# Decay and input factor of a gated recurrence from a rough exponential and one Newton step, in place of a VectorE reciprocal

## What was changed

The reciprocal of 1+q is replaced. ScalarE makes a rough value r = 1 + exp(-2 y) (two Exp instructions of 128x512, one Identity of 128x1024), which is 2/(1+q) up to the accuracy of the tables; VectorE does one Newton step, n = (1+q) r and -(4-n) r, in two instructions of 128x1024. The square root moves from slot 0 to slot 1, behind the exponential, and is scaled so that the signs and factors come out (the tanh of the input gate is negated for the same reason). The product with the root moves from slot 4 to slot 3, the magnitude on ScalarE from slot 5 to slot 4. The turns' difference and the root are kept in rg in place of rb and rd.

```diff
-                def denominator():
-                    act.wait_ge(sg["root_ready"], a + 1)
-                    A(rc[:, :, :], rc[:, :, :], ACT.Identity, bias=1.0).then_inc(sg["q1_ready"], 1)
+                def rough_inverse():
+                    for g in range(NG):
+                        last = A(rd[:, g, :], rb[:, g, :], ACT.Exp, scale=sp4[:, g:g + 1], bias=sp4[:, g:g + 1])
+                    last.then_inc(sg["rough_made"], 1)
+                    act.wait_ge(sg["rough_made"], a + 1)
+                    A(rd[:, :, :], rd[:, :, :], ACT.Identity, bias=1.0).then_inc(sg["rough_ready"], 1)
                 def root():
                     act.wait_ge(sg["q_ready"], NG * (a + 1))
-                    A(rd[:, :, :], rc[:, :, :], ACT.Sqrt).then_inc(sg["root_ready"], 1)
+                    act.wait_ge(sg["phase_wrapped"], NG * B * (a + 1))
+                    A(rg, rc[:, :, :], ACT.Sqrt, scale=1.0 / 16).then_inc(sg["root_ready"], 1)
...
-                    act.wait_ge(sg["gain_ready"], a + 1)
-                    A(rc[:, :, :], rc[:, :, :], ACT.Identity, scale=2.0, bias=mone[:, :]).then_inc(sg["mag_ready"], 1)
+                    act.wait_ge(sg["inv_ready"], a + 1)
+                    A(rc[:, :, :], rd[:, :, :], ACT.Identity, scale=-0.5, bias=mone[:, :]).then_inc(sg["mag_ready"], 1)
...
-                    if a2 and hm == 0:
+                    if a2 and hm == 1:
+                        rough_inverse()
                         root()
-                    if a2 and hm == 1:
-                        denominator()
...
-                    if a2 and hm == 5:
+                    if a2 and hm == 4:
                         magnitude()
...
-                def invert(n):
-                    dve.wait_ge(sg["q1_ready"], a + 1)
-                    g, bb = seg[n]
-                    V.reciprocal(rc[:, g, cols(bb)], rc[:, g, cols(bb)]).then_inc(sg["inv_ready"], 1)
+                def nearness():
+                    dve.wait_ge(sg["rough_ready"], a + 1)
+                    dve.wait_ge(sg["root_ready"], a + 1)
+                    V.scalar_tensor_tensor(rc[:, :, :], rc[:, :, :], 1.0, rd[:, :, :], ALU.add, ALU.mult)\
+                     .then_inc(sg["near_made"], 1)
+                def invert():
+                    dve.wait_ge(sg["near_made"], a + 1)
+                    V.scalar_tensor_tensor(rd[:, :, :], rc[:, :, :], 4.0, rd[:, :, :], ALU.subtract, ALU.mult)\
+                     .then_inc(sg["inv_ready"], 1)
...
-                    V.scalar_tensor_tensor(ra[:, :, :], ra[:, :, :], 1.0, rd[:, :, :], ALU.add, ALU.mult)\
+                    V.scalar_tensor_tensor(ra[:, :, :], ra[:, :, :], 1.0, rg, ALU.subtract, ALU.mult)\
...
                         if hm == 2:
-                            invert(0)
-                            invert(1)
+                            nearness()
                         if hm == 3:
-                            invert(2)
-                            invert(3)
+                            invert()
+                            root_gain()
                         if hm == 4:
-                            root_gain()
                             gain()
```

More of the change, by code:

```diff
@@ L78, in adaln_block @@
         sp2 = sb("sp2", [P, NG], f32)
+        sp4 = sb("sp4", [P, NG], f32)
         turn = sb("turn", [P, NG], f32)
@@ L149, in adaln_block @@
             "g_done", "g_free",
-            "turns_ready", "q_ready", "root_ready", "q1_ready", "phase_summed", "phase_rounded", "turns_off",
-            "phase_wrapped", "phase_ready", "half_made", "sin_ready", "halfsq_ready", "cos_ready", "inv_ready",
+            "turns_ready", "q_ready", "root_ready", "rough_ready", "phase_summed", "phase_rounded", "turns_off",
+            "phase_wrapped", "phase_ready", "half_made", "sin_ready", "halfsq_ready", "cos_ready", "rough_made", "near_made",
+            "inv_ready",
             "root_gain", "gain_ready", "mag_ready", "vr_ready", "vi_ready", "ur_cos", "ui_cos", "ur_sin", "ui_sin",
@@ L613, in e3 @@
                         act.wait_ge(sg["row_made"], 2)
-                        act.wait_ge(sg["sp_made"], 3)
+                        act.wait_ge(sg["sp_made"], 5)
                     p0, g = 64 * (kt % 2), kt // 2
-                    A(ra[p0:p0 + 64, g, :], PX[kt % 2][0:64, :], ACT.Tanh, scale=0.5 * UNSCALE,
+                    A(ra[p0:p0 + 64, g, :], PX[kt % 2][0:64, :], ACT.Tanh, scale=-0.5 * UNSCALE,
                       bias=bgc[0:64, kt:kt + 1])
@@ L628, in decay @@
                             .then_inc(sg["q_ready"], 1)
+                def rough_inverse():
[4 more added lines that the diff above has]
+                    A(rd[:, :, :], rd[:, :, :], ACT.Identity, bias=1.0).then_inc(sg["rough_ready"], 1)
                 def root():
                     act.wait_ge(sg["q_ready"], NG * (a + 1))
-                    A(rd[:, :, :], rc[:, :, :], ACT.Sqrt).then_inc(sg["root_ready"], 1)
-                def denominator():
-                    act.wait_ge(sg["root_ready"], a + 1)
-                    A(rc[:, :, :], rc[:, :, :], ACT.Identity, bias=1.0).then_inc(sg["q1_ready"], 1)
+                    act.wait_ge(sg["phase_wrapped"], NG * B * (a + 1))
+                    A(rg, rc[:, :, :], ACT.Sqrt, scale=1.0 / 16).then_inc(sg["root_ready"], 1)
                 def sines():
                     act.wait_ge(sg["phase_ready"], a + 1)
+                    act.wait_ge(sg["rough_ready"], a + 1)
                     A(rb[:, :, :], rf, ACT.Sin, scale=TWO_PI / 2).then_inc(sg["half_made"], 1)
@@ L840, in softplus @@
                 V.tensor_scalar(turn[:, :], turn[:, :], 0.5 / TWO_PI, None, ALU.mult).then_inc(sg["sp_made"], 1)
-                V.tensor_scalar(bgc[:, :], bgc[:, :], 0.5, None, ALU.mult).then_inc(sg["sp_made"], 1)
+                for p0, half in ((0, -0.5), (64, 0.5)):
+                    V.tensor_scalar(bgc[p0:p0 + 64, :], bgc[p0:p0 + 64, :], half, None, ALU.mult).then_inc(sg["sp_made"], 1)
+                dve.wait_ge(sg["sp_made"], 1)
+                V.tensor_scalar(sp4[:, :], sp2[:, :], -2.0, None, ALU.mult).then_inc(sg["sp_made"], 1)
             def set_up(hm):
@@ L969, in sum_phase @@
                     dve.wait_ge(sg["phase_rounded"], b + 1)
-                    dve.wait_ge(sg["q_ready"], NG * (b + 1))
-                    V.tensor_tensor(by_seg(rb[:, :, :]), phase, ph[:, :, 0:SEQ], ALU.subtract)\
+                    V.tensor_tensor(by_seg(rg), phase, ph[:, :, 0:SEQ], ALU.subtract)\
                      .then_inc(sg["turns_off"], 1)
@@ L976, in wrap_phase @@
                     for g, bb in seg:
-                        V.tensor_tensor_scan(ph[:, g * B + bb, 1:SEQ + 1], rf[:, g, cols(bb)], rb[:, g, cols(bb)], 0.0,
+                        V.tensor_tensor_scan(ph[:, g * B + bb, 1:SEQ + 1], rf[:, g, cols(bb)], rg[:, g, cols(bb)], 0.0,
                                              ALU.add, ALU.subtract).then_inc(sg["phase_wrapped"], 1)
@@ L997, in gain @@
                     dve.wait_ge(sg["root_gain"], a + 1)
-                    dve.wait_ge(sg["inv_ready"], len(seg) * (a + 1))
-                    V.tensor_tensor(ra[:, :, :], ra[:, :, :], rc[:, :, :], ALU.mult).then_inc(sg["gain_ready"], 1)
+                    dve.wait_ge(sg["inv_ready"], a + 1)
+                    V.tensor_tensor(ra[:, :, :], ra[:, :, :], rd[:, :, :], ALU.mult).then_inc(sg["gain_ready"], 1)
                     dve.wait_ge(sg["gain_ready"], a + 1)
@@ L1010, in rotate_in @@
                         dve.wait_ge(sg["vr_ready"], a + 1)
+                        dve.wait_ge(sg["mag_ready"], a + 1)
                         V.tensor_tensor(rd[:, :, :], rb[:, :, :], xr, ALU.mult).then_inc(sg["ur_cos"], 1)
```

## The program it belongs to

```python
gate_x = sigmoid(block_diag_linear(x_h, Wg_x, bg_x))
gate_a = sigmoid(block_diag_linear(x_h, Wg_a, bg_a))
log_a = -8.0 * gate_a * softplus(a_real_param)
log_a_imag = a_imag_param * gate_a
mag = exp(log_a)
a_re, a_im = mag * cos(log_a_imag), mag * sin(log_a_imag)
xr, xi = gate_x * x_h[..., :Dh], gate_x * x_h[..., Dh:]
norm = sqrt(1.0 - exp(2.0 * log_a))
xr, xi = norm * xr, norm * xi
hr, hi = associative_scan(complex multiply-add, (a_re, a_im, xr, xi), axis=1)
```

## Baseline

| what | before |
| --- | --- |
| median of three executions | 2227.35 us (2227.13 to 2227.73) |
| span of the profiled execution | 2223.9 us |
| PE busy | 1958.7 us (88%), 9058 instructions |
| DVE busy | 1779.8 us (80%), 2751 instructions |
| ACT busy | 1141.6 us (51%), 1818 instructions |
| POOL busy | 855.3 us (38%), 472 instructions |
| chain that ended last | PE 39%, DVE 34%, issue 13%, ACT 11%, POOL 1% |

### Its profile

The page is one execution under the profiler, slowest core; times in us unless marked ns, Lnnn a source line. Parts: engine busy times, 40 slices in busy tenths (PEclk is TensorE's granted clock), DMA queues, the critical chain, the costliest instruction groups (busy, mean ns, idle before and its releaser), DMA issues.

```text
span 2223.9 us, 27933 instructions
## 1 busy us (share of the span) xinstructions
PE 1958.7 (88%) x9058; PEld 1073.8 (48%) x9058; DVE 1779.8 (80%) x2751; ACT 1141.6 (51%) x1818; POOL 855.3 (38%) x472
## 2 busy tenths in 40 slices
PE   6551799999899989999998989999998999999998
PEld 4431345545454545545454545445454545445454
DVE  6869796987979696987879696987879696988842
ACT  5574645546363645546363645546363645446342
POOL 3334242443525252433425162534425162534432
PEclk9565899999999999999999999999999999999999
DMA  6321000101000010101010010001010010000000
GB/s 219 120 62 38 19 19 1 39 20 38 19 34 23 19 38 0 38 19 38 19 38 19 19 38 9 29 19 38 19 38 19 19 38 19 19 19 20 20 20 19
DMA packets 47208, 71.94 MB, mean 32 GB/s; under 512 B 6209, under 2 KB 14401, under 8 KB 47170
## 3 DMA queue, kind: packets, MB, share of 16 engines
q1 hardware_dynamic: 47170, 71.46, 9.3%
HBM read 54.67 MB, written 16.78 MB: 32 GB/s over the span
## 4 chain that ended last, share of the span: by engine, by line
PE 39%; DVE 34%; issue 13%; ACT 11%; POOL 1%; DVEq 1%; SPq 0%; ACTq 0%; DMA 0%; POOLq 0%
PE PU L443 8%; PE PG L443 8%; PE Y L453 8%; PE PX L385 7%; PE PX L308 6%; DVE hb L1079 4%; DVE hr L1084 3%; DVE rfg L1029 3%; ACT ev L574 3%; DVE ra L1017 2%; DVE ph L965 2%; DVE xs L1054 2%; ACT hid L688 2%; DVE ph L977 2%; DVE h L947 1%
## 5 line engine op out<-in xcount | busy, mean ns | idle before, releaser
L1218 POOL TENSOR_TENSOR hid<-hid 128x512 f32<-128x512 f32 x240 | 410.2, 1709 | 884.4 <-ACT hid L701 884.4
L443 PE MATMUL PU<-h,wgu 128*128 128x512 f16 x2048 | 498.0, 387 | 99.8 <-DVE hb L1079 99.8
L453 PE MATMUL Y<-wpr,hr 128*128 128x512 f32 x2048 | 568.1, 420 | 0.0
L443 PE MATMUL PG<-h,wgu 128*128 128x512 f16 x2048 | 491.1, 381 | 4.9 <-DVE h L947 2.5
L695 ACT ACTIVATE hr<-hb 128x512 fp32r<-128x512 f32 x256 | 160.9, 628 | 624.3 <-DVE hb L1079 624.0
L453 PEld LDWEIGHTS Y<-wpr,hr 128*128 128x128 f32 x2048 | 387.5, 190 | 104.6 <-issue 2.7
L443 PEld LDWEIGHTS PU<-h,wgu 128*128 128x128 bf16 x2048 | 195.3, 99 | 366.5 <-DVE hb L1079 145.8
L443 PEld LDWEIGHTS PG<-h,wgu 128*128 128x128 bf16 x2048 | 179.3, 98 | 261.6 <-issue 53.5
L1079 DVE SCALAR_TENSOR_TENSOR hb<-PU,hid 128x512 f32<-128x512 f32 x256 | 175.0, 684 | 157.9 <-PE PU L443 149.7
L1084 DVE TENSOR_TENSOR hr<-hb,hr 128x512 fp32r<-128x512 f32 x256 | 219.7, 858 | 62.1 <-ACT hr L695 60.6
L688 ACT ACTIVATE hid<-PG 128x512 f32<-128x512 f32 x256 | 150.2, 587 | 215.8 <-PE PG L443 215.7
(11 more groups left out here) (162 smaller groups left out, 2708.1 us busy)
## 6 DMA issues: line engine op xcount, KB each, us to landing
z<-in_L_attn_x_dram SPq DMA_DIRECT2D x32, 512.0 KB, 4.0
x1n<-in_L_attn_x_dram SPq DMA_DIRECT2D x32, 512.0 KB, 3.9
out_dram<-x1c SPq DMA_DIRECT2D x32, 512.0 KB, 2.8
x1c<-in_L_ffn_w_gate_up_dram SPq DMA_DIRECT2D x32, 256.0 KB, 3.6
x1c<-in_L_ffn_w_proj_dram SPq DMA_DIRECT2D x16, 256.0 KB, 3.1
x1n<-in_L_wmod_dram SPq DMA_DIRECT2D x3, 1024.0 KB, 5.2
xri<-in_L_wmod_dram SPq DMA_DIRECT2D x3, 1024.0 KB, 6.2
rfg<-in_L_attn_W_in_dram SPq DMA_DIRECT2D x1, 1024.0 KB, 8.5
```

The lines of the kernel that those rows point to most:

```text
L443: last = mm(bank[:, :], wgu[:, k, up * H + hm * P:up * H + (hm + 1) * P], h2[:, p, k, :], start=k == p == 0, stop=k == KD - 1 and p == 1)
L453: last = mm(Y[j][:, :], hr[:, hm % 4, p, j * P:(j + 1) * P], wpr[:, hm, :], start=hm == p == 0, stop=hm == HM - 1 and p == 1)
L1218: G.tensor_tensor(ssum[:, :], ssum[:, :], sq[:, :], ALU.add).then_inc(sg["sum_done"], 1)
```

## Timing with the edit

Change in run time: +0.58%.

The changed kernel takes 2240.82 us (median of 4 executions, 2239.59 to 2242.08) against 2227.54 us for the kernel before in the same session. The ratio is 1.0058 with a 95% interval of 1.0044 to 1.0073: slower by 13.3 us, where a gain of 19.5 us was forecast. The profiled execution spans 2237.8 us (before: 2223.9).

A forecast was written before the change was run, and what follows sets the result against it. TensorE and VectorE were taken to pace a pass in turn. A gain of 1.1 us in each of 15 passes, 16.5 us, plus about 3 us in the weight preparation made 2227.35 - 19.5, about 2208 us, range 2194 to 2221.

The forecast's parts named there:

- VectorE's time falls by 4.4 us in a pass, most of it where VectorE had time: Slots 2 and 3: four reciprocals of 1.72 us become two instructions of 1.22 us; most of the saving falls in slack.
- The root's product leaves slot 4, and what counts is its 1.2 us: Slot 4: the 1.22 us product moves into the reciprocals' room; at most slot 7's 2.60 us wait can come back.
- A little more comes where VectorE and GpSimd get less in each other's way: Each pass: less mutual hindrance of VectorE and GpSimd lifts the expected gain from 0.9 to 1.1 us.
- ScalarE's silu ends 20.1 us into the pass, and the gate matmuls of slot 3 slip by 0.8 us, half of it absorbed: Slots 1 to 3: ScalarE's longer queue delays the silu; TensorE slips about 0.8 us, half absorbed before VectorE limits again.
- The first recurrence, during the weight preparation, gives 3 us: Weight preparation, once: VectorE works there without pause, so about 3 us of the 4.4 us saved are gained.
- The way to a slower kernel that the prediction named: ScalarE's queue in slot 1 holds up slots 2 and 3 by 2 us a pass: about 2242 us; slower: 0.09.
- the 1.1 us of the forecast: Gain expected in each of 15 repeated passes, 16.5 us: product less slip 0.9 us, plus less VectorE and GpSimd hindrance.

The follow-up runs named there:

- ScalarE's part alone: The changed kernel with VectorE's four reciprocals and its product with the root put back in their old slots: 2235.46 us, against 2226.73 before.
- VectorE's part alone: The kernel before with two two-operand instructions replacing the four reciprocals and the root's product in slot 3, ScalarE untouched: 2232.15 us, against 2226.73 before.

## Review

### Why the prediction failed

The main cause: the instructions that replaced the reciprocals have two operands in SBUF, and beside such work VectorE and GpSimd stall each other. With the new instructions exchanged for one-operand instructions of nearly the same length, all else as changed, the kernel took 2215.4 and 2216.7 us instead of 2240.8, and its repeated pass 123.5 us instead of 125.1. With only the instruction in slot 2 left at two operands the pass was still 125.0 us. The second part of the outcome is ScalarE's longer queue, which costs 8.7 us when it is the only thing changed, nearly all of it once, before the second chunk's pass.

The Trainium skill has the rule, on the page "SBUF — State Buffer", section "SBUF: two separate sides": a VectorE instruction with two SBUF inputs and a GpSimd instruction that reads SBUF take a shared port pair as an exclusive lock, and the one that comes second is blocked until the first is done. The traces agree: the subtraction of slot 5 takes 2.65 us in place of 0.68 and ends 0.5 us after GpSimd's rotation, and GpSimd's two additions take 4.02 us in place of 2.96 while VectorE's new 1.22 us instruction runs.

Point by point:

- "VectorE's time falls by 4.4 us in a pass, most of it where VectorE had time." Right in kind: the reciprocals' 107.3 us in total became 43.1, 4.0 us in a pass. But stalls lengthened other VectorE instructions, the short subtraction of the hidden tile by 34.8 us in total, and VectorE's busy time fell by only 37.9 us, 2.4 in a pass.
- "The root's product leaves slot 4, and what counts is its 1.2 us." Right in the net, but not alone. From the hidden tile of slot 4 to that of slot 5 VectorE took 4.67 us instead of 8.00; 2.0 of these 3.3 us are a multiplication (1.23 us instead of 2.17) and a subtraction (1.76 instead of 2.86) that stalled less beside GpSimd. From slot 5 to slot 6 it took 10.29 us instead of 8.10, as the next subtraction stalled for 2.65 us instead of 0.68. The stall had moved on by a slot, and what was left of the gain, 1.1 us, is about the product's 1.2.
- "A little more comes where VectorE and GpSimd get less in each other's way." This is the step that failed, with its sign. The new instructions were priced by their own time, like the product with the root, and what they would do to GpSimd was put at nothing. A reciprocal of 1.7 us has one operand: its shortest and longest were 1.69 and 1.75 us, and GpSimd's two additions beside the first of them took 2.96 us. The two-operand instruction of 1.22 us in slot 2 held those additions up by 1.06 us. From there the delay went through ScalarE's square and silu to the next gate matmuls and to VectorE's tile of slot 3, 1.5 us late. This delay is more than all that the product gave, and instead of 1.1 us gained, a pass lost 0.59.
- "ScalarE's silu ends 20.1 us into the pass, and the gate matmuls of slot 3 slip by 0.8 us, half of it absorbed." The times were right: it ended at 1046.35 - 1026.39 = 19.96 us, and the matmuls started 0.66 us later in the pass. More was absorbed than half: ScalarE's part alone lengthened a pass by only 0.10 us. The net of the product and this slip was also added up a little high: 1.2 less 0.4 is 0.8 us, not 0.9.
- "The first recurrence, during the weight preparation, gives 3 us." Wrong in sign: 6.5 us were lost before the second chunk's pass. VectorE's part alone did gain 1.4 us there (that pass began at 401.1 us instead of 402.5). But the root, its load and the exponentials now stand on ScalarE ahead of the cast of the next weights, 4.9 us where there were 1.05; the cast began at 173.26 instead of 167.55. VectorE's time was looked at there, ScalarE's was not. The first feed-forward pass began 5.1 us late and lost another 1.4; in it, where nothing else fills slot 1, the hidden tile of slot 2 came 11.7 us after that of slot 0 instead of 7.5. How the 6.5 us split is rough. The granted clock in a stretch of the preparation, 124 to 142 us, was 0.88 of full speed before and 0.82 after, for a reason that stays open, and 1.4 us of the delay arose in it. And in the six profiles of kernels with ScalarE's longer queue the second chunk's pass began 4.5 to 8.2 us late.

The way to a slower kernel that the prediction named, ScalarE's queue holding up slots 2 and 3 in every pass, is not what happened, although the time it gave, 2242 us, is close: with ScalarE's part alone the pass was 124.64 us, with VectorE's part alone 125.05, and 124.54 before. That the time came close is chance.

With the two-operand collisions of slots 2 and 3 out of the way, the pass was 1.04 us shorter than before, close to the 1.1 us of the forecast. That is partly luck: in that run VectorE won 2.7 us between the tiles of slots 4 and 5, more than the product's 1.2, and lost 1.5 to a stall between those of slots 5 and 6. The forecast had neither, and it took off 0.4 us for ScalarE's slip, which cost 0.1.

### What to carry to other kernels

Count a VectorE instruction by its operands in SBUF as well as by its time: a longer one-operand instruction beside busy GpSimd can be cheaper than a shorter two-operand one. When a change puts two-operand work into a slot, look up what GpSimd runs in that slot and who waits for it next; here that was ScalarE's square, and through ScalarE's in-order queue the next silu. Do not count a stall as gone when it leaves one instruction: moving a multiplication out of the way of a stalled subtraction shortened the pass by 0.5 us only, as the next two instructions stalled instead. And price the passes of the start-up for every engine: work that is hidden in the repeated pass can stand first in the queue there.

### What the runs showed of the hardware

- Taking VectorE time away made the kernel slower: with the reciprocals exchanged for two-operand instructions that take 3.6 us less in a pass, and with ScalarE's program untouched, the pass grew by 0.51 us.
- VectorE and GpSimd stall each other both ways: a VectorE subtraction of 0.68 us took 2.65 us and ended 0.5 us after the GpSimd instruction that it met, and a GpSimd addition of 1.26 us took 2.31 us beside a two-operand VectorE instruction of 1.22 us. Beside reciprocals and statistics it took 1.26 to 1.27 us, and beside a two-operand instruction with one operand in PSUM two additions took 2.54 us.
- A table load of ScalarE took 1.283 us, each time; exponential, root and silu in turn took three of them in a pass.
